# Output stores issued by ScalarE instead of SyncE in a fused attention and quantised-projection kernel

**Profile.** The page is one execution under the profiler, slowest core; times in us unless marked ns, Lnnn a source line. Parts: engine busy times, 40 slices in busy tenths (PEclk is TensorE's granted clock), DMA queues, the critical chain, the costliest instruction groups (busy, mean ns, idle before and its releaser), DMA issues.

```text
span 3131.4 us, 68715 instructions
## 1 busy us (share of the span) xinstructions
PE 2931.9 (94%) x25793; PEld 2597.1 (83%) x25856; DVE 2220.3 (71%) x4205; ACT 1653.5 (53%) x2957; POOL 1165.9 (37%) x1644
## 2 busy tenths in 40 slices
PE   2999989999899998999989999999999999899997
PEld 2888878988789887898878887889878898788885
DVE  5558866588665886568865698556885579855786
ACT  2444665456644565445654456544565446644455
POOL 3003770047600575005840158301682026800276
PEclk9999999999999999999999999999999999999998
DMA  5001220022200221011210112101221021200111
GB/s 213 1 29 55 75 76 2 29 68 62 76 2 29 75 75 56 2 55 56 67 56 2 62 58 68 46 1 62 65 65 42 2 75 63 64 32 22 34 48 48
DMA packets 83635, 157.83 MB, mean 50 GB/s; under 512 B 8256, under 2 KB 41024, under 8 KB 78656
## 3 DMA queue, kind: packets, MB, share of 16 engines
q1 hardware_dynamic: 83264, 152.99, 14.5%
HBM read 114.43 MB, written 38.54 MB: 49 GB/s over the span
## 4 chain that ended last, share of the span: by engine, by line
PE 67%; issue 10%; POOL 9%; ACT 5%; DVE 5%; DMA 3%; SPq 1%; POOLq 0%; ACTq 0%; DVEq 0%
PE WORK L490 8%; PE WORK L492 8%; PE WORK L491 8%; PE EB L628 8%; PE EB L607 4%; PE WORK L596 4%; PE SBANK L490 3%; PE EB L490 3%; PE SBANK L491 3%; PE SBANK L492 3%; PE EB L492 2%; PE SBANK L587 2%; PE EB L491 2%; PE EB L711 2%; PE SBANK L588 2%
## 5 line engine op out<-in xcount | busy, mean ns | idle before, releaser
L304 POOL TENSOR_TENSOR TINY<-HALF 128x1 f32<-128x1 f32 x8 | 1.5, 193 | 1298.9 <-PE SBANK L588 1298.9
L467 POOL TENSOR_TENSOR PR<-PR,SM 128x1024 f32<-128x1024 f32 x128 | 242.6, 1906 | 286.4 <-DVE SM L1070 286.4
L946 DVE SCALAR_TENSOR_TENSOR KT<-WORK,BIAS,KT 64x512 fp32r<-64x512 f32 x256 | 192.0, 750 | 151.1 <-ACT KT L755 148.0
L490 PE MATMUL WORK<-WSH,XH 128*128 128x256 f32 x1024 | 293.2, 286 | 6.1 <-issue 6.0
L490 PE MATMUL SBANK<-XH,WQH 128*128 128x256 f32 x1024 | 295.0, 288 | 0.0
L1029 DVE TENSOR_TENSOR ETB<-WORK,ETB 128x512 fp32r<-128x512 f32 x256 | 174.6, 690 | 167.4 <-ACT ETB L821 165.3
L491 PE MATMUL WORK<-WSL,XH 128*128 128x256 f32 x1024 | 289.8, 283 | 0.0
L492 PE MATMUL WORK<-WSH,XL 128*128 128x256 f32 x1024 | 289.8, 283 | 0.0
L492 PE MATMUL SBANK<-XH,WQL 128*128 128x256 f32 x1024 | 289.5, 283 | 0.0
L491 PE MATMUL SBANK<-XL,WQH 128*128 128x256 f32 x1024 | 289.3, 283 | 0.0
L755 ACT ACTIVATE KT<-WORK,BIAS 64x512 fp32r<-64x512 f32 x256 | 174.9, 683 | 207.2 <-PE WORK L492 203.5
(11 more groups left out here) (174 smaller groups left out, 9294.2 us busy)
## 6 DMA issues: line engine op xcount, KB each, us to landing
XRAW<-in_turned_dram SPq DMA_DIRECT2D x64, 512.0 KB, 4.2
XR<-_attn_hidden_states_dram SPq DMA_DIRECT2D x128, 256.0 KB, 2.7
out_dram<-ZB SPq DMA_DIRECT2D x128, 256.0 KB, 2.1
WSH<-wv_split SPq DMA_DIRECT2D x8, 1024.0 KB, 5.2
WSL<-wv_split SPq DMA_DIRECT2D x8, 1024.0 KB, 7.2
WSH<-wo_split SPq DMA_DIRECT2D x8, 1024.0 KB, 4.9
WSL<-wo_split SPq DMA_DIRECT2D x8, 1024.0 KB, 7.0
QRHS<-q_kept SPq DMA_DIRECT2D x8, 512.0 KB, 5.3
```

The costliest lines, as they stand in the source:

```text
L467: nc.gpsimd.tensor_tensor(pr, pr, SM[:, s, :].rearrange("p (h a) -> p h a", a=1).to_broadcast([P, HEADS, LM]), ALU.mult).then_inc(b_norm, 1)
L490: nc.tensor.matmul(out_ap, lh, rh, start=start, stop=False)
L946: ins = nc.vector.scalar_tensor_tensor(KT[other, q, toks], w[r, :], BIAS[r, G + g:G + g + 1], KT[r, q, toks].bitcast(F32), ALU.add, sub)
```

**Old kernel.**

- median of three runs: 3140.67 us (3138.86 to 3142.14)
- profiled execution: 3133.37 us, span 3131.4 us
- PE busy: 2931.9 us (94%)
- VectorE busy: 2220.3 us (71%)
- ScalarE busy: 1653.5 us (53%)
- GpSimd busy: 1165.9 us (37%)
- stores of ZB: 128, of 256 KB each

**Task.**

```python
attn1, attn2, attn3 = softmax(q @ k_l.T), softmax(q_l @ k_l.T), softmax(q_l @ k.T)
out = attn1 @ (pinv(attn2, 6) @ (attn3 @ v)) @ Wout + bout
x = layernorm(x + out)
q_x, q_w = round(x / sx), round(rhs / sw)      # int8, per row and per column
x = layernorm(x + (q_x @ q_w) * sx * sw)       # this is stored
```

**Patch.** The two places where SP stores a tile, and its helper, go away. ScalarE's step ON gets a wait for its own activation's semaphore, and then issues the same store from ScalarE's own DMA queue. The order of all other loads and steps is the same, and so are sizes, buffers and the wait for the stores in step SC.

```diff
-                def store(d, s):
-                    sp.wait_ge(o_done, b * TILES + d * 2 + s + 1)
-                    sp.dma_start(o_t[bass.ds(b * TILES + d * 2 + s, 1)].rearrange("a p d -> p (a d)"), ZB[:, s, :]
-                                 ).then_inc(stored[s], 16)
-
...
                     for s in range(2):
                         if 0 < i < DUOS:
                             load_residual(i, s)
-                    for s in range(2):
-                        if i >= 2:
-                            store(i - 2, s)
                     if i + 1 < DUOS:
                         load_next(i + 1)
                 if not last:
                     sp.wait_ge(e_ready, b * TILES + TILES)
                     load_value_weights()
-                for s in range(2):
-                    store(DUOS - 1, s)
...
                         act.wait_ge(z_rstd, b * TILES + d * 2 + s + 1)
                         nc.scalar.activation(ZB[:, s, :], ZB[:, s, :], ACT.Identity, bias=NMR[:, 2 + s:3 + s],
                                              scale=RSTD[:, 2 + s:3 + s]).then_inc(o_done, 1)
+                        act.wait_ge(o_done, b * TILES + d * 2 + s + 1)
+                        act.dma_start(o_t[bass.ds(b * TILES + d * 2 + s, 1)].rearrange("a p d -> p (a d)"), ZB[:, s, :]
+                                      ).then_inc(stored[s], 16)
```

**Forecast.** The prediction took TensorE to bound the kernel (67% of the chain of waits). One in seven of ScalarE's added 64 to 77 us reaches it, 9 to 11 us, with little removed: 3149 us, range 3139 to 3168.

**After the run.** Slower: a run takes 2.2% more time than it did.

The changed kernel took 3209.24 us (median of 4 runs, 3196.53 to 3214.17) against 3139.77 us (4 runs, 3130.71 to 3142.14), a ratio of 1.0221 with a 95% interval of 1.0185 to 1.0256. It lost 69.5 us. The two profiled executions, whose rows follow, lie further apart: spans of 3212.2 and 3131.4 us, 80.8 us.

What follows compares the result with a forecast made beforehand.

Steps and rivals of the forecast that it cites:

- ScalarE gets 0.5 to 0.6 us more to do per store: ScalarE's stream, 128 times: lost 0.14 us overlap plus semaphore notice, and an issue of 0.36 us; 64 to 77 us extra.
- One in seven of these microseconds reaches TensorE: Most of ScalarE's added time falls into its idle time; one in seven added microseconds reaches PE, 9 to 11 us.
- The sum: One in seven of ScalarE's 64 to 77 us reaches PE, 9 to 11 us, with little removed: 3149 us.
- the final normalisation lead only to the store: Chain of waits: other ScalarE links lead to the next matmul, the final normalisation only to the store; ACT holds 5%.
- The issue adds about 0.36 us to ScalarE's time: ScalarE's store issue, 128 times, was taken to be about as long as on SP, 0.36 us each.
- Little is removed: SP issued stores promptly; waiting for stores costs only 16.1 us in 19 waits, mostly the 2.1 us transfer, which stays.
- the loads gain nothing: Loads standing behind a store on SP have long leads, so freeing them moves nothing.
- The best case: SP's issue came late; the 16.1 us of store waits halve, ScalarE's additions vanish in its slack: about 3132 us.

**Why the prediction was wrong.**

The direction was right, the size was not: about 9 us were forecast, 3149 us with 3168 as the upper end, and 69.5 us came.

The main cause: behind a final normalisation ScalarE now waits for it and issues the store, so that its next step, where it is ready, starts 0.64 us later (after 1.36 us in place of 0.72), and at the six turns of the batch loop 2.0 to 2.9 us later (6.46 in place of 3.53 at the second). By this TensorE's waits for it became longer and the clock fell to 1.2 GHz behind them, 218 us of the span in place of 88. TensorE's busy time rose by 50.8 us for the same matmuls and its idle time by 30.0 us, in the profiled executions, which lie 80.8 us apart. Extra matmuls ahead of three of TensorE's waits in each batch brought the 218 us down to 63 and gave the changed kernel 40.6 us back. With them in both kernels the change cost 13.3 us; of the 56 us between this and 69.5, 13.5 are what they cost the kernel before. So the clock is the larger part, 41 us by what came back and 51 us by TensorE's busy time, and the longer waits themselves are the rest.

Point by point:

- *ScalarE gets 0.5 to 0.6 us more to do per store, 64 to 77 us in all.* About right: 0.64 us where the next step is ready, which is 82 us at most, and 65 us summed over what lies between each normalisation and its next step. The parts were off: the wait alone, with the stores left on SP, put 0.13 us in, so the issue with what goes with it is 0.5 us, although the row of the issue says 0.34.
- *One in seven of these microseconds reaches TensorE, 9 to 11 us.* This is the step that failed. The kernel lost 69.5 us, as much as ScalarE's delay in all. No row gave the one in seven: of the two normalisations that were looked at, one had slack for about half of the delay and the other for none, and TensorE's idle time at the last quantised transposes of a batch grew by all of it, from 2.33 to 2.98 us. Nor is the share fixed. The wait alone cost 3 to 6 us for 17 us of ScalarE's time (0.13 us each), the wait with a copy of a constant 26 us for 63 us (0.49 us each), the change 69.5 us for 82 us, and the wait with the issue of a 2 KB copy 71.3 us for 118 us (0.92 us each). Up to the change the share grows with the delay, as if slack took the first part; beyond it the loss hardly rises, and the time at 1.2 GHz falls from 218 to 160 us. Why is open.
- *Not in the sum at all: the clock.* The sum priced TensorE's wait by its length alone. At the turn from the second batch to the third the changed kernel's TensorE sat at clock 0.50 from 846 to 850 us, behind its longer hole; the kernel before stayed at 1.00 behind its own, shorter one. Over the first seven batches the clock fell at this hole seven times after and twice before. 218 us at 1.2 GHz in place of 88 us explain the 50.8 us of longer matmuls: a busy window of 2 us held 6 matmuls there and 11 at full clock, so a microsecond there does about half the work, and 130 us more of it lose at most 65 us.
- *Not in the sum at all: the turn of the loop.* With the last two stores of each batch issued by SP again, 22.7 of the 69.5 us came back. The prediction had the final normalisation lead only to the store. But ScalarE's branch back follows it as well, and the next batch's first operation, for which TensorE waits; from the last but one normalisation to it, 3.53 us became 6.46 us, and TensorE sat idle for 2.2 to 3.1 us ahead of the landmark product, where it had not waited. That it is the branch which is reached later is a reading: at the one turn with straight code behind it, 1.43 us became 2.85 us and TensorE did not wait.
- *The issue adds about 0.36 us to ScalarE's time, wherever in its order it stands.* Not so. With each store issued one step later, all of them still by ScalarE, the kernel took 3157.66 us against 3141.82 us. In this kernel the issue is cheap while the engine has an operation at work and dear behind the engine's own wait.
- *Little is removed, and the loads gain nothing; at best the wait for stores halves and the kernel takes 3132 us.* Little was removed: the wait for stores to land fell by 5.5 of 16.1 us, and the transfer stayed at 2.1 us. The best case did not come, as ScalarE's additions did not vanish in its slack. That the loads gain nothing was not measured by itself. With all stores on SP and only a copy of 2 KB issued by ScalarE in their place, the kernel took 3213.59 us, so neither the stores' new queue nor SP's new order is needed for the loss. That copy's issue is longer, 0.53 us, so a small part of either is not excluded; with all stores on ScalarE, each issued a step later, the whole loss was 15.8 us, which bounds it. The Trainium skill, DMA: Bandwidth & Descriptors, section "Issuing engines are not separate DMA queues", says that DMAs run on the same 16 DMA engines whichever engine starts them, and that issuing from several engines saves only the sequencer's time to start a DMA. The landing time of 2.1 us in both kernels agrees with it. Here SP's 0.356 us per issue had cost nothing that showed, and ScalarE's 0.338 us did.

**What to carry to other kernels.**

Ask of a DMA issue what stands ahead of it in that engine's order: behind an independent operation it ran almost unseen (the next operation started 0.04 us behind its end), behind the engine's own wait it pushed the next step from 0.72 to 1.36 us, and ahead of a loop's branch it pushed the next iteration back (3.53 to 6.46 us). An engine that is 53% busy is no reserve if the bottleneck waits for its operations at a few places. Where TensorE is the bottleneck, a longer wait has to be priced with the slower matmuls behind it: read the granted clock behind the holes that are already there.

**What the runs showed of the hardware.**

- The same issue of 256 KB took 0.338 us on ScalarE and 0.356 us on SP; one of 2 KB from DRAM to DRAM took a median of 0.53 us. The smaller transfer had the longer issue.
- ScalarE's wait for its own last operation added just 0.13 us to a chain of 0.72 us.
- TensorE's granted clock fell at every one of seven holes of 2.98 us in the changed kernel, and at two of the seven that answer to them in the kernel before, which are 2.33 us long.
- Extra matmuls whose results are thrown away made the changed kernel 40.6 us faster and the kernel before 13.5 us slower.
- Across the end of the batch loop ScalarE had 1.95 us of idle "issue" before the next batch's first operation where no store stood ahead of the branch, and 4.29 us where one did, of which the issue itself was 0.34 us and 3.79 us came behind its end.
